# A graph layer's opening: first destination rows from columns of x, and a turn between two tables

### What is the reference?

```python
h_src = node_features[src]
h_dst = node_features[dst]
msg_in = jnp.concatenate([h_src, h_dst, edge_features], axis=-1)
messages = jax.nn.silu(msg_in @ W1 + b1) @ W2 + b2
aggregated = jax.ops.segment_sum(messages, dst, num_segments=num_nodes)
count = jax.ops.segment_sum(jnp.ones((dst.shape[0],), messages.dtype), dst, num_segments=num_nodes)
aggregated = aggregated / jnp.clip(count, 1.0)[:, None]
gate_in = jnp.concatenate([node_features, aggregated], axis=-1)
gate = jax.nn.sigmoid(gate_in @ Wg + bg)
transform = jnp.tanh(gate_in @ Wt + bt)
updated = gate * node_features + (1.0 - gate) * transform
...
x = _layernorm(x + normed * gamma + beta)
```

### Which lines change?

Iteration 0's windows are no longer read from the stored destination table. Four pieces of 64 columns of x transposed are loaded, TensorE multiplies them by W1's middle slice between portions of the second table, and VectorE adds b1. TensorE turns group 0's gathered rows between portions 4 and 5 of the first table, and the other groups each just after the first rows of the group before. ScalarE issues iteration 0's edge loads only after portion 3 of x transposed has landed, and makes iteration 0's one-hot matrices before the parts. VectorE copies two portions before it prepares indices; the second and third parts of the source table, which the picks need, are made during iterations 0 and 1, behind iteration 0's work.

```diff
+EDGES_AT = 3
+SOON = 2
+TURN_AT = 5
+XW_AT = 12
...
+            sp.wait_ge(base_in, 16)
+            for j in range(NG):
+                base = load_base(sp, 0, j)
+                sp.dma_start(xw[:, j, :], xT[:, bass.ds(base, WIN)]).then_inc(xw_in, 16)
...
             def body(i):
+                if first(i):
+                    return
                 for j in range(NG):
...
-                    if first(i) and j == 0:
+                    if isinstance(i, int) and i == 1 and j == 0:
                         sp.wait_ge(pdst_out, 16 * len(STORES))
...
-            for j in range(NG):
-                load_edges(act, 0, j)
             nc.scalar.activation(aggcnt[:, 0, :].rearrange("p (b f) -> p b f", f=P),
...
+            act.wait_ge(xT_in[EDGES_AT], 16)
+            for j in range(NG):
+                load_edges(act, 0, j)
...
+                    if first(i) and j < NG - 1:
+                        onehot_T(1, j)
                     if first(i) and j == NG - 1:
                         next_idx(1, 0)
+                        act.wait_ge(rest_ready, 2)
+                        nc.scalar.activation(parts[:, 1, :, :], rest, ACT.Copy).then_inc(part_ready[1], 1)
...
+            act.wait_ge(prep, BASE_COL)
+            for j in range(NG):
+                onehot_T(0, j)
+            act.wait_ge(flag_ready, 1)
+            bad_v = act.value_load(flag[0:1, 0:1], min_val=0, max_val=3 * P)
             with act.If(bad_v == 0):
                 act.wait_ge(psrc_sb, NCH)
                 nc.scalar.activation(parts[:, 0, :, :], pst[:, 0, :, :], ACT.Copy).then_inc(part_ready[0], 1)
-                for j in range(NG):
-                    onehot_T(0, j)
                 load_weights()
-                act.wait_ge(rest_ready, 1)
-                nc.scalar.activation(parts[:, 1, :, :], rest, ACT.Copy).then_inc(part_ready[1], 1)
...
+            def first_columns():
+
+                pe.wait_ge(flag_ready, 1)
+                pe.wait_ge(src16_ready, 1)
+                pe.wait_ge(xw_in, 16 * NG)
+                for j in range(NG):
+                    mm = nc.tensor.matmul(pxw[DE:P, j * D:(j + 1) * D], lhsT=xw[:, j, :], rhs=w1d[:, :],
+                                          start=True, stop=True)
+                mm.then_inc(xw_mm, 1)
...
+                    if n == TURN_AT:
+                        turn_rows(0)
+                    if n == XW_AT:
+                        first_columns()
...
             def first_products(j):
 
-                pe.wait_ge(window_in[j], 16)
+                pe.wait_ge(xw_ready, 1)
+                pe.wait_ge(win_in, 16)
...
+                pe.wait_ge(pdst_sb, NCH)
                 for j in range(NG):
-                    turn_rows(j)
-                    if j == 1:
-                        pe.wait_ge(pdst_sb, NCH)
-                    if j > 0:
-                        first_rows(j - 1)
-                first_rows(NG - 1)
-                for j in range(NG):
+                    first_rows(j)
+                    if j < NG - 1:
+                        turn_rows(j + 1)
                     first_products(j)
...
+            for n in range(SOON):
+                keep_chunk(n)
+            dve.wait_ge(base_in, 16)
+            dve.wait_ge(tab_in, 32)
...
+            for n in range(SOON, NCH):
+                keep_chunk(n)
+            dve.wait_ge(bad_mm, 1)
+            nc.vector.tensor_copy(flag[:, :], pflag[0:1, 0:1]).then_inc(flag_ready, 1)
+            nc.vector.tensor_scalar(src16[:, :], pflag[0:ITERS, P:(1 + NQ) * P], float(AWAY), None,
+                                    ALU.add).then_inc(src16_ready, 1)
+            rows_back(0)
+            dve.wait_ge(b1_in, 16)
+            for n in range(NCH, 2 * NCH):
+                keep_chunk(n)
+            dve.wait_ge(xw_mm, 1)
+            nc.vector.tensor_tensor(win[DE:P, :, :], pxw[DE:P, 0:NG * D].rearrange("p (j f) -> p j f", f=D),
+                                    b1_bc[DE:P, :].rearrange("p (a f) -> p a f", a=1).to_broadcast([WIN, NG, D]),
+                                    ALU.add).then_inc(xw_ready, 1)
...
-                    if first(i) and j == 0:
+                    if isinstance(i, int) and i == 1 and j == 1:
                         dve.wait_ge(part_ready[1], 1)
...
+                rows_back(1)
                 for j in range(NG):
...
+                    prepare(0, j)
+                rows_back(2)
+                dve.wait_ge(part_ready[0], 1)
+                dve.wait_ge(tab_mm, 2 * NCH)
+                take_rest(0, NB // 2)
+                rows_back(3)
+                take_rest(NB // 2, NB)
```

More of the change, by code:

```diff
@@ L141, in gnn_kernel @@
         win = sb("win", [P, NG, D])
+        xw = sb("xw", [P, NG, WIN])
         gath = sb("gath", [P, NG, GT, D])
@@ L206, in gnn_kernel @@
         pfold = pnx
+        pxw = pagg[1]
         psrcb = pna[:, KEPT:KEPT + NQ * P // 2]
@@ L235, in gnn_kernel @@
         PREP = 22
+        BASE_COL = 15
+        PREP_IDENT = 5
+        base_in = sem("base_in")
+        xw_in = sem("xw_in")
+        xw_mm = sem("xw_mm")
+        xw_ready = sem("xw_ready")
         bad_ready = sem("bad_ready")
@@ L442, in body @@
             def body(i):
+                if first(i):
+                    return
                 for j in range(NG):
-                    if not first(i):
-                        sp.wait_ge(pre_done[j], i)
+                    sp.wait_ge(pre_done[j], i)
                     if j == 0 and is_picked(i, PICKED[0]):
@@ L448, in body @@
                     base = load_base(sp, i, j)
-                    if not first(i) and not (isinstance(i, int) and i == 1 and j < AHEAD):
+                    if not (isinstance(i, int) and i == 1 and j < AHEAD):
                         load_edges(sp, i, j)
-                    if first(i) and j == 0:
+                    if isinstance(i, int) and i == 1 and j == 0:
                         sp.wait_ge(pdst_out, 16 * len(STORES))
@@ L557, in _ @@
             act.dma_start(src_i[:, :], src_pt).then_inc(src_in, 16)
+            act.dma_start(base_i[:, :], base_tab.to_broadcast([P, NBASE])).then_inc(base_in, 16)
             act.dma_start(dst_i[:, :], dst_pt).then_inc(tab_in, 16)
-            act.dma_start(base_i[:, :], base_tab.to_broadcast([P, NBASE])).then_inc(tab_in, 16)
             act.dma_start(open_i[:, :], open_tab.to_broadcast([P, NBASE])).then_inc(tab_in, 16)
@@ L604, in place_bias @@
                                   vec_parts[0:1, :, lo:lo + 2 * D]).then_inc(bias_in, 16)
-            act.wait_ge(flag_ready, 1)
-            bad_v = act.value_load(flag[0:1, 0:1], min_val=0, max_val=3 * P)
             def stage_copy(b, s, m):
@@ L693, in body @@
                     silu(i, j)
+                    if first(i) and j < NG - 1:
+                        onehot_T(1, j)
                     if first(i) and j == NG - 1:
                         next_idx(1, 0)
+                        act.wait_ge(rest_ready, 2)
+                        nc.scalar.activation(parts[:, 1, :, :], rest, ACT.Copy).then_inc(part_ready[1], 1)
                     if j == 0 and closed(i, 1) is not None:
                         stage_xg(*in_turn(closed(i, 1)))
-                    if j > 0 and near(i, j, 3) and not first(near(i, j, 3)[0]):
+                    if j > 0 and not first(i) and near(i, j, 3):
                         onehot_T(*near(i, j, 3))
@@ L750, in _, with turn_rows @@
         def _(pe):
+            def turn_rows(j):
+                pe.wait_ge(gath_in[j], 16 * GT)
+                if j == 0:
+                    pe.wait_ge(prep, PREP_IDENT)
+                if j >= len(turned):
+                    pe.wait_ge(rowsT_ready, j + 1 - len(turned))
+                for c in range(GT):
+                    mm = nc.tensor.matmul(turned[j % len(turned)][:, c * P:(c + 1) * P], lhsT=gath[:, j, c, :],
+                                          rhs=ident[:, :], start=True, stop=True)
+                mm.then_inc(turn_done, 1)
+            def first_columns():
[6 more added lines that the diff above has]
+                mm.then_inc(xw_mm, 1)
             n = 0
@@ L815, in pre_products @@
             def pre_products(i, j):
-                pe.wait_ge(window_in[j], i * 16 + 16)
+                pe.wait_ge(window_in[j], i * 16)
                 pe.wait_ge(ohT_ready, i * NG + (j + 1))
@@ L842, in picked_rows @@
                 return mm
[L844 to L852, removed]
             def first_rows(j):
@@ L1006, in _, with keep_chunk, rows_back @@
                 nc.vector.memset(cblk[s][EACH:EACH + PIECES, :], 1.0).then_inc(prep, 1)
-            dve.wait_ge(tab_in, 48)
+            def keep_chunk(n):
+                lo, hi = n % NCH * XCH, min((n % NCH + 1) * XCH, NB)
+                bk = banks[n % len(banks)][:, 0:(hi - lo) * D].rearrange("p (b f) -> p b f", f=D)
+                dve.wait_ge(tab_mm, n + 1)
+                if n < NCH:
+                    nc.vector.tensor_copy(pst[:, 0, lo:hi, :], bk).then_inc(psrc_sb, 1)
+                else:
```

(26 more changed lines are left out.)

### Where does the old version spend its time?

One profiled execution on the slowest core, in us unless ns is written; L12 is line 12 of the kernel. 1 busy time (PEld: TensorE's weight loads), 2 busy tenths in 40 slices (PEclk: granted clock), 3 DMA queues, 4 the chain that ended last, 5 costly groups with the idle time before them and its releaser, 6 DMA issues.

```text
span 493.1 us, 18816 instructions
## 1 busy us (share of the span) xinstructions
PE 457.9 (93%) x5756; PEld 410.1 (83%) x5757; DVE 392.4 (80%) x1267; ACT 305.5 (62%) x829; POOL 356.8 (72%) x381
## 2 busy tenths in 40 slices
PE   5768799999999999999999999999999999999860
PEld 5766699898998889989899989998988998898730
DVE  8873666978888888888878888888888888888675
ACT  2546866657666666665766666665666666656630
POOL 5775777777777777777777777777777777777731
PEclk9998999999999999999999999999999999999995
DMA  7975544545455455454455545545454554545410
GB/s 219 308 203 145 162 125 119 150 117 146 134 139 132 120 141 144 125 148 124 141 130 138 134 119 150 136 127 148 125 135 130 140 145 112 163 116 140 125 38 17
DMA packets 60841, 67.94 MB, mean 138 GB/s; under 512 B 13334, under 2 KB 40813, under 8 KB 60813
## 3 DMA queue, kind: packets, MB, share of 16 engines
q1 hardware_dynamic: 43565, 39.91, 28.6%
q0 software_dynamic: 11840, 24.27, 19.6%
q10 hardware_dynamic: 5408, 3.42, 2.5%
HBM read 62.66 MB, written 4.89 MB: 137 GB/s over the span
## 4 chain that ended last, share of the span: by engine, by line
PE 84%; DMA 4%; DVE 3%; SPq 3%; issue 2%; POOL 1%; DVEq 0%; ACT 0%; POOLq 0%
PE pre L839 38%; PE pre L822 21%; PE pagg L879 12%; PE pagg L888 3%; PE pnx L794 3%; PE pagg L882 3%; PE pna L812 2%; DMA w1d<-in_W 2%; POOL gath L515 1%; DMA src_d<-src 1%; PE pre L762 1%; SPq L411 1%; PE pnx L801 1%; SPq L421 1%; DMA win<-pdst_d 1%
## 5 line engine op out<-in xcount | busy, mean ns | idle before, releaser
L515 POOL DMA_INDIRECT gath<-psrc_d,idx x354 | 336.9, 952 | 111.8 <-issue 104.3
L839 PE MATMUL pre<-parts,pick 128*128 128x128 bf16 x3450 | 207.6, 219 | 0.0
L839 PEld LDWEIGHTS pre<-parts,pick 128*128 128x128 bf16 x3450 | 201.3, 99 | 3.1
L668 ACT ACTIVATE h<-pre 128x512 f32<-128x512 f32 x104 | 61.6, 593 | 93.8 <-DVE pre L1208 71.5
L822 PE MATMUL pre<-win,lhs 128*128 128x128 f32 x800 | 116.4, 289 | 1.9 <-issue 1.1
L1217 DVE TENSOR_TENSOR pick<-pna,node_ids 128x640 bf16<-128x640 uint16 x230 | 99.8, 484 | 5.1 <-ACT pna L660 2.5
L822 PEld LDWEIGHTS pre<-win,lhs 128*128 128x128 f32 x800 | 97.6, 192 | 7.2 <-issue 1.9
L879 PE MATMUL pagg<-h,onehot 128*64 128x128 f32 x832 | 68.9, 286 | 6.4 <-issue 4.0
L631 ACT ACTIVATE lhs<-dstb,base_col 64x512 f32<-64x512 int32 x104 | 73.4, 705 | 1.9 <-DMA lhs<-in_efT 1.2
L1208 DVE TENSOR_TENSOR pre<-pre,gath 128x512 f32<-128x512 f32 x100 | 63.3, 633 | 13.3 <-issue 7.4
L634 ACT ACTIVATE lhs<-lhs 64x512 f32<-64x512 f32 x104 | 65.2, 627 | 3.3
(11 more groups left out here) (150 smaller groups left out, 380.6 us busy)
## 6 DMA issues: line engine op xcount, KB each, us to landing
dstb<-in_dst_flat SPq DMA_DIRECT2D x100, 128.0 KB
lhs<-in_efT SPq DMA_DIRECT2D x100, 128.0 KB
gath<-psrc_d,idx POOLq DMA_INDIRECT x354
win<-pdst_d SPq DMA_DIRECT2D x104, 32.0 KB
xT_blk<-in_xT SPq DMA_DIRECT2D x25, 64.0 KB, 2.1
x_all<-in_x SPq DMA_DIRECT2D x25, 64.0 KB, 2.2
xT_all<-in_xT SPq DMA_DIRECT2D x6, 256.0 KB, 7.5
srcb<-src_d SPq DMA_DIRECT2D x23, 64.0 KB
```

The source lines that it names most:

```text
L515: nc.gpsimd.indirect_dma_start(out=gath[:, j, c, :], out_offset=None, in_=psrc_d, in_offset=bass.IndirectOffsetOnAxis(ap=idx[:, j, c:c + 1 ...
L668: nc.scalar.activation(h[:, j, :, :], pre[j][:, :].rearrange("p (c f) -> p c f", f=D), ACT.Silu).then_inc(h_ready, 1)
L839: mm = nc.tensor.matmul(pre[j][:, PC * D:(PC + 1) * D], lhsT=pick[PICKED.index(j)][:, b, :], rhs=parts[:, k, b, :], start=False, stop=(b = ...
```

### How long did it take before?

| what | value |
| --- | --- |
| time, median of 3 runs (lowest to highest) | 496.56 us (494.45 to 497.37) |
| the profiled execution: its time, and its span | 495.05 us, 493.1 us |
| busy: TensorE, VectorE, GpSimd, ScalarE | 457.9, 392.4, 356.8, 305.5 us |
| table gathers on GpSimd (L515): number, busy, idle just before them | 354, 336.9 us, 111.8 us (104.3 of it "issue") |
| the third part on VectorE (L1257), 13 instructions | 4.3 us |
| chain that ended last, by engine | TensorE 84%, DMA 4%, VectorE 3% |

### What was expected?

GpSimd's gather queue was taken as the bound: 3.5 us from the stall, up to 0.6 at the start, about 1 from small waits, less some 0.8, gave 4.3 us, from 496.6 to 492.3 us (range 489.6 to 495.6).

### Faster or slower?

Change in run time: -0.33%.

The changed kernel takes 495.2 us (median of 13 runs, 493.45 to 496.05), the kernel before, run beside it, 497.09 us (13 runs, 494.22 to 499.01). The ratio is 0.9967, 95% interval 0.9952 to 0.9983: about a third of a per cent faster, a gain of 1.9 us by the medians where 4.3 were forecast. The profiled execution of the changed kernel took 495.38 us with a span of 493.6 us; that of before, at 495.05, was a quick one for its kernel, so the two traces are compared stretch by stretch and not by their ends.

A forecast was written before the change was run, and what follows sets the result against it.

The forecast's parts named there:

- case within half a per cent: Whole kernel: time within 0.5% of the kernel before, chance 0.20.
- that of a larger gain: Whole kernel: faster by over 0.5%, chance 0.72.
- The start of the table gathers: End of the opening: first table gather, at 25.50 us before, hardly moves, with 0.88 us of waiting ahead of it.
- the danger that the prediction named: Opening: source table's last store pushed back about 6 us by a late gather, all gathers later, kernel at 499.5 us.
- up to 0.6 at the start: Start of the table gathers: up to 0.6 us won from the 0.88 us of waiting there.
- the estimate that iteration 1's windows would be issued 7 us earlier: Iteration 1: windows issued some 7 us earlier, so group 0's sum comes near 42 us and not 49.
- the one on the third part: Iteration 1: VectorE's 4.3 us takes back some of TensorE's gain, but the last gather arrives no earlier than about 47 us.
- 3.5 us from the stall: Iteration 2's first gather: its 3.54 us stall at 49.75 us, waiting for iteration 1's group 0 sum, goes.
- about 1 of the 3.1 us of small later waits: Gather queue from 48 us on: about 1 us won of 3.1 us of small later waits.
- The 0.8 us set aside for added work in the opening: Opening: some 0.8 us lost to added work, subtracted from the gains.

### Why was the prediction partly right and its size wrong?

The forecast was 492.3 us, 4.3 us faster than before; 1.9 us were measured, and the time of 495.2 us lies at the upper edge of the range. The gain of 0.33% falls in the case within half a per cent, which was given a chance of 0.20, and not in that of a larger gain, which was given 0.72.

What bounds the kernel was read rightly: GpSimd's gather queue sets the end. Over ten profiled executions of eight kernels the last gather ended between 468.75 and 474.90 us, and the execution took 21.7 to 23.0 us more each time. TensorE's lead is worth only what it takes out of that queue. With the windows of iteration 0 made on the chip, TensorE finished iteration 0's products 4.1 us sooner (35.5 against 39.6 us), and the queue's 354 gathers still follow each other with 0.94 us of work and a 0.30 us gap.
The Trainium skill (Perfetto Trace Analysis, section "DMA Instruction — SWDGE (GPSIMD)") says that such a row ends when the last descriptor is written and not when the data has moved. The trace agrees: a gather's row is 0.94 us, and near the end of the kernel before 2.48 us pass from the start of one until VectorE is released by its data.

The start of the table gathers was also right: forecast to move hardly at all, it went from 25.50 to 25.71 us, and in a second execution of each kernel from 25.99 to 25.95. So the danger that the prediction named, a source table stored 6 us later, did not come; but the "up to 0.6 at the start" in its sum came to nothing.

One step was too large: the estimate that iteration 1's windows would be issued 7 us earlier and group 0's sum (VectorE's addition of the gathered rows) come near 42 us and not 49. The first of these windows were issued 4.4 us earlier (35.70 against 40.11), and the sum came at 46.26 us in one execution and 44.95 in another, where the kernel before had 48.29 and 47.37. On the way TensorE had waited 2.39 us for a copy by ScalarE, which had itself waited 2.32 us for iteration 1's edges. What was left of the lead ended the first stall in one execution and left 1.51 us of it in the other.

The step that failed outright is the one on the third part: that VectorE's 4.3 us for it inside iteration 1 take only some of TensorE's gain, as iteration 1's last gather is not in before about 47 us anyway. That looked at the first stall alone. When the first stall shrinks, the queue reaches iteration 2's group 2 sooner: in the changed kernel that gather could have started at 56.78 us (55.54, plus 0.94 and 0.30), and it needs VectorE's sum of iteration 1's group 2. That sum came at 57.73 us, later than the 55.30 of before, and the queue stalled there for 2.71 us. Before the change the stall of 3.54 us ahead of group 0 had hidden this. So the term "3.5 us from the stall" was 2.0 won at the first stall (3.54 to 1.51) and 2.4 lost at the new one (2.71 less the ordinary 0.30); in a second profiled execution the first stall was gone and 2.1 were lost at the second.

The main cause of the small gain is that the preparation of the picks (of source rows by TensorE, which need three bfloat16 parts of the source table) was put in front of that sum, in two pieces and not one. Before the change both pieces were made between 31.2 and 38.5 us, ahead of iteration 1. The prediction named only VectorE's third part. ScalarE's second part, 2.85 us at the end of iteration 0, stands ahead of the copy of group 3's sums, and so ahead of TensorE's next product and of the third part itself. With the third part alone left out, the sum came only 1.1 us earlier (56.67), a stall of 1.95 us stayed, and the kernel took 494.21 us. With the second part alone left out, the sum came at 53.76 us, the stalls were gone, and the kernel took 493.87 us, although the third part was still made. With both left out it came at 50.95 us and the kernel took 492.33 us, 5.2 us under the kernel before on the same chip; the changed kernel gains 1.7 to 1.9. So the two pieces cost about 3.3 us by the medians (5.2 less 1.9) and 2.7 by the ratios (0.9913, 0.9885 to 0.9941, against 0.9967, 0.9952 to 0.9983): enough for the 2.4 us that were missing.

The ten traces show what each piece does. Where the second part was left out, group 1's sum began at 45.9 to 46.4 us (three executions); everywhere else it began at 48.9 to 50.4, in the kernel before too. From there to group 2's sum 7.35 us passed, to 0.01, in all four executions that had the third part in between, whether TensorE's granted clock from 50 to 55 us was 0.50 or 1.00: VectorE was busy without a break. Without the third part in between it was 4.9 us (the kernel before) and 4.5 (both parts left out) with a granted clock of 1.00 there, and 6.3 to 7.2 us in the four executions where it was 0.50 to 0.85. By these differences the third part costs 2.4 to 2.8 us on this path at the higher clock, and 0.2 to 1.1 where it was lowered.

TensorE's clock thus has a share in what leaving out the third part alone can win, and none, in the changed kernel itself, in the stretch from group 1's sum to group 2's, although it fell there too: after 10 us in which TensorE was busy for 5.4 us, the granted clock was 0.59 and then 0.72 in the two stretches from 50 to 60 us, and eight products took 2.07 us that took 1.16 us shortly before. The kernel before had 0.84 and 0.82 from 40 to 50 us, and in its second execution 0.69 from 50 to 55, where its group 2 sum was late as well (56.98 us).
The Trainium skill (TensorE: Matmul & The Clock Gate, section "What's actually happening") puts it that "the default state is throttled, and activity releases the throttle"; the trace of the changed kernel agrees, as TensorE was busy throughout from 55 to 60 us and the granted clock was 1.00 from 60 to 70.

Putting iteration 1's one-hot matrices back to their old place, away from a 5.30 us wait of ScalarE for edges, gave 495.09 us beside 495.43 without it, and with both parts left out 492.46 beside 492.33: no difference that can be told. With the third part alone left out it gave 492.23 beside 494.21, with intervals that overlap (0.9866 to 0.9929, and 0.9911 to 0.9965).

A smaller term was a misreading: "about 1 of the 3.1 us of small later waits". Those were ordinary gaps of 0.30 us that the profile had put down to a semaphore (seven for the indices, 2.1 us, and three for VectorE's sums); there was nothing to win. The kernel now has 22 such waits, 6.7 us, at the same pace of the queue. The 0.8 us set aside for added work in the opening can't be read off as a term of its own.

What stays open: the medians differ by 1.9 us, but two profiled executions of the same kernel differ by 1.6 in the end of their queue, and the two of each kernel lost 3.24 and 3.22 us in the opening before, 3.69 and 2.08 after. That is 0.35 us by the means, so the opening alone, in these traces, doesn't account for all of the measured gain; the rest lies within their scatter, of which one gap of 2.07 us near 281 us in the kernel before is a part. With one part left out the times (494.21 us without the third, 493.87 without the second) are not clear of the changed kernel's by their intervals; only the traces tell them apart. And with the third part left out and the one-hot matrices put back, the kernel took 492.23 us although it still made the second part; its profiled execution, the slowest of four, still lost 2.00 us in the opening, and that of the kernel with both parts left out, the quickest of six, 0.26. So the three kernels that took 492.2 to 492.5 us can't be told apart by their times, and how the gain divides between the two pieces and the one-hot order stays open.

### What carries over to other kernels?

When one stall of a queue that issues without pause is to be removed, look at what the queue meets next: each later item has its own deadline, and the old stall may have been hiding that its input was late. Work moved out of the way of one stage lands in front of another; ask of each engine in turn, in program order, what now stands behind it, small copies above all. A wait that is exactly as long as the ordinary gap between two instructions is not a stall, whatever releaser it is put down to.

### What did the runs show of the hardware that was not expected?

- The closing after the last gather has two lengths: 21.7 to 21.8 us in six of the ten executions and 22.5 to 23.0 in the other four, and in those four TensorE's granted clock was lowered between 466 and 478 us. Five of the other six had 1.00 there; the sixth, whose queue ended first, at 468.75 us, had 0.85 in the second half. Nothing was run to show whether the clock is the cause. TensorE's stretch from 472 to 478 us, with iteration 1's one-hot matrices put back (23.0 us after the last gather) and then in the changed kernel (21.7 us):

```profile
472.00:478.00 6.00, 4.99 (x19) 0.72 0.14 24
```

```profile
472.00:478.00 6.00, 4.36 (x31) 1.00 0.13 23
```

- Seven of the ten executions have one gap of 0.8 us or more in the gather queue near 280 us for which the profile shows no wait ("issue"): 0.82 to 0.84 us in six, 2.07 in one of the kernel before. The other three have none there. Nothing was run to find its cause.
